# Reordered instruction queues in a one-core hybrid block (attention, experts, state-space mix): head, convolutions, output tail, and loads on two queues

## The chip, the cores and the metric

The kernel runs on one core of a Trainium2 chip. The metric is the device time of one execution in microseconds (us), taken over several runs. A core has five instruction queues that run side by side and meet only at semaphores: TensorE (PE in the profile, its weight loads PEld), VectorE (DVE), ScalarE (ACT), GpSimd (POOL) and SyncE (SP, which here issues DMAs). Each queue is worked off strictly in the order in which the program writes it, so an instruction that waits holds back everything behind it on its engine.

## The reference, cut to what matters

The input `x` is [4, 512, 128]. Four residual blocks follow one another:

```
x = x + attention(layernorm(x))            # 16 heads, relative positions, projection Wp, bias bp
x = x + experts(layernorm(x))              # 8 experts, argmax of the gate chooses one; adds the normed x too
x = x + mix(layernorm(x))                  # state-space mix, below
x = x + experts(layernorm(x))
```

and the mix, for each sequence, is

```
z, xBC, dt = split(u @ W_in)               # 256, 512 and 32 columns
xBC = silu(causal 4-tap convolution of xBC)
dt = softplus(dt + dt_bias);  A = -exp(A_log)
y = chunked scan of x, B, C with decays exp(cumulative sums of A*dt), 64 tokens in a chunk, 32 heads
y = layernorm(y * silu(z)) * norm_w + norm_b
out = y @ W_out
```

## The kernel before, in words

`project` and `attend` do the attention of all four sequences and leave the heads' outputs in `o_all`. The change touches only what follows, `mix` (line 798). All of `mix` is written as five blocks, one for each engine, and the order of the lines in a block is the order of the queue; there is no planner. Order between engines comes from `wait_ge` on semaphores.

**Head of the mix (once).** PE turns `o_all` of each sequence (`turn_o`, L1582), ACT copies it out (`turned_out`, L1395), PE multiplies it by Wp (`project`, L1590), DVE adds it to `x_all` (`project_in`, L1066). For the first two sequences DVE then computes mean and variance (`first_stats`, L1072 to L1076), ACT takes the square root (`first_deviation`, L1399), DVE makes scale and offset (`first_scale`, L1081 and L1083), and ACT applies them (`first_apply`, L1404). DVE also prepares weights (L1096 to L1100) and then raises `pass_ok` (L1104), which PE awaits before the first experts because their banks were in use.

**Two groups.** The rest is a loop over `g` in 0 and 1, with two sequences (`b`) of four 128-token tiles in each. In a group:

- *First experts.* PE turns the normed tiles (`turn(0, b)`, L1612), ACT copies them (`turned_copy`, L1420), PE computes gate scores (L1621) and eight expert units for a sequence (`experts`, L1640; a unit is one tile by four experts, two instructions in the trace). DVE finds the argmax (L1139 to L1147) and adds most units to `res` (`add_experts`, L1164, in three turns). Two units a sequence go another way: ACT weighs them (`weigh`, L1430) and GpSimd sums them into `res` (`add_weighed`, L1004 to L1008). Before either, GpSimd starts `res` from `x_all` and the normed tiles (`base(0, b)`, L991); for the second group that also waits until the store of the first group's output has left `res` (`out_ok`).
- *Convolutions.* Eight pairs `j` of sequence and 128-channel row. Six go through one matmul (`conv_in`, L1668), a first tap on ACT (`last_tap`, L1463), three taps on DVE (`tap`, L1189) and a silu on ACT (L1444). Two (`by_tensor`, j = 3 and 7) are done by PE with eight instructions (L1661) and a silu (L1441). In between lie the gates (`gate_in`, L1697, and `gate`, L1448) and the chain of `dt`: `dt_raw` (L1674), DVE steps that end with `dA` (L1239), PE's cumulative sums `sums_turned(b)` (L1682), which are then split into three bf16 parts by ACT and DVE in turn (`sum_high` L1452, `sum_rest` L1195, `sum_middle` L1456 and L1457, `sum_low` L1199). SP stores the parts to DRAM (L954), waits for that, and loads them back in another layout with four DMAs into `cum_s` (L957) and six into `cum_l` (L962). `sums(b)` (L1690) gives the chunk decays, whose Exp on ACT is L1503.
- *Tiles.* `log_decay(n)` (L1769) needs the loaded parts, ACT takes Exp (`decays`, L1512), DVE and GpSimd multiply by the scores (`mixed`), PE forms the states and outputs (`state_terms` L1779, `within` L1796, and so on), eight tiles in a pipeline.
- *Output tail.* Gated outputs are normed on DVE (`y_spread`, `y_apply`, L1330 and L1333), turned by PE (`y_turn`, L1846), copied by ACT (`y_turned_copy`, L1538), multiplied by W_out (`y_out`, L1870) and added to `res` (`add_out`, L1339). Then come the norm (L1110 to L1122), gate and experts of the last block, with the same division between DVE and ACT with GpSimd, and the store (L967).

The rule for what PE does between the convolutions of before is a loop with conditions; its core is

```
for j in range(1, J):
    if j > 1 and j in by_vector:
        conv_in(j)
    if j == 3:
        conv_in(by_tensor[0])
    if j == 6:
        conv_in(by_tensor[1])
    if j == 3:
        pe.wait_ge(dts_ok, g * DT_STEPS + DT_STEPS)
        sums_turned(0)
    ...
```

so that PE's order is gates, conv 2, conv 3, sums_turned(0), conv 4, sums_turned(1), conv 5, sums, conv 6, conv 7, then the turns of x and B (`x_down`, L1706, and `b_down`, L1711), then `log_decay(0)`.

## Time and profile before

| | |
|---|---|
| Median of 3 runs | 608.79 us (607.68 to 609.13) |
| Profiled execution, its own time | 604.95 us |
| Span of the profiled execution | 603.1 us |
| Mean granted TensorE clock | 0.953 of 2.4 GHz |
| PE busy | 519.4 us (86%) |
| DVE busy | 440.9 us (73%) |
| ACT busy | 345.0 us (57%) |
| POOL busy | 198.0 us (33%) |
| The mix in the span | from 339.4 us to the end |

Times in the profile are counted from the first instruction. The profiled execution took 1.85 us more than its span, and 3.84 us less than the median of the runs. The shares of busy time are averages over attention and mix; for this change they say little, because the mix is a sequence of short stages in which first one engine and then another ends last. A granted clock of 1.00 is 2.4 GHz, 0.50 is 1.2 GHz; a value between is a stretch that had both.

### The profile page before, as it was taken

What the parts mean: (1) busy time and instruction counts of PE and PEld (TensorE: products, weight loads), DVE (VectorE), ACT (ScalarE), POOL (GpSimd) and SP (SyncE); (2) the same over time, 40 slices, a digit from 0 to 9 for tenths busy, and PEclk for the clock granted to TensorE, in tenths of its full rate; (3) what the DMA queues carried; (4) which work ended last, traced back from release to release, by engine and by line L of the source; (5) the groups of instructions that cost most, each with busy time, mean ns of one, the idle gap of its engine ahead of it and who ended that gap; (6) DMA issues with size and microseconds to landing.
All of it is one profiled execution on the core that took longest, in us unless ns stands there. A gap on an engine that the chain in (4) does not pass through costs nothing. (4 is left out here: it accounts for less than half of the span.)

```text
span 603.1 us, 20781 instructions
## 1 busy us (share of the span) xinstructions
PE 519.4 (86%) x7916; PEld 342.0 (57%) x7916; DVE 440.9 (73%) x1635; ACT 345.0 (57%) x745; POOL 198.0 (33%) x193
## 2 busy tenths in 40 slices
PE   3607999999999999999999768878989988879886
PEld 2404666666666666676666644545656536446662
DVE  6623777767777777777776359887988888778867
ACT  2703666666676666667666443768754437587531
POOL 5006613233321223332220315005853440048623
PEclk9966999999999999999999879899998987999979
DMA  5787643344444334444410360010000100010001
GB/s 155 233 246 187 156 111 97 76 113 127 123 117 104 89 86 117 127 121 114 101 48 3 101 162 1 0 27 15 4 2 2 35 1 2 17 24 4 2 1 35
DMA packets 40062, 46.49 MB, mean 77 GB/s; under 512 B 7057, under 2 KB 31313, under 8 KB 40017
## 3 DMA queue, kind: packets, MB, share of 16 engines
q1 hardware_dynamic: 39252, 44.61, 28.2%
q10 hardware_dynamic: 765, 1.28, 0.6%
q8 instruction: 29, 0.48, 0.3%
q14 instruction: 16, 0.13, 0.1%
HBM read 38.66 MB, written 7.21 MB: 76 GB/s over the span
## 5 line engine op out<-in xcount | busy, mean ns | idle before, releaser
L717 PE MATMUL psum<-rel,qd 128*32 128x256 f32 (+9 forms) x2048 | 126.2, 348 | 19.7 <-DMA ks<-k_parts 19.7
L554 POOL TENSOR_TENSOR qd<-qr,cst 128x512 f32<-128x512 f32 (+1 forms) x32 | 76.2, 2382 | 166.6 <-DMA qr<-q_late 145.6
L757 PE MATMUL psum<-cst,pr 128*128 128x128 f32 x640 | 98.3, 284 | 0.4 <-ACT pr L662 0.4
L671 ACT ACTIVATE pt<-psum 128x128 f32<-128x128 f32 (+3 forms) x128 | 55.7, 435 | 69.5 <-PE psum L757 66.4
L757 PEld LDWEIGHTS psum<-cst,pr 128*128 128x128 f32 x640 | 67.7, 140 | 27.9 <-issue 24.2
L620 DVE COPY pt<-psum 128x128 f32<-128x128 f32 (+3 forms) x128 | 62.3, 487 | 19.7 <-PE psum L757 18.8
L717 PEld LDWEIGHTS psum<-rel,qd 128*32 128x32 f32 x2048 | 45.7, 111 | 49.4 <-issue 38.3
L614 DVE TENSOR_REDUCE negm<-psum 128x1 f32<-128x32 f32 (+9 forms) x160 | 52.5, 339 | 23.5 <-PE psum L736 14.4
L730 PE MATMUL psum<-ks,qs 96*32 96x32 bf16 (+15 forms) x1024 | 68.7, 283 | 0.0
L662 ACT ACTIVATE pr<-pr,negm 128x352 f32<-128x352 f32 (+2 forms) x96 | 58.9, 646 | 8.2 <-DVE negm L602 8.2
L1640 PE MATMUL psum<-ex_sb,c_xnT 128*128 128x512 f32 x128 | 60.9, 623 | 2.7 <-DVE res L1164 2.7
L665 ACT ACTIVATE pr<-psum,negm 128x32 f32<-128x32 f32 (+9 forms) x160 | 56.2, 404 | 4.7 <-DVE negm L614 3.9
L1164 DVE SCALAR_TENSOR_TENSOR res<-psum,onehot,res 128x128 f32<-128x128 f32 x192 | 51.7, 341 | 8.5 <-PE psum L1640 4.2
L771 PE MATMUL psum<-pt,vh 128*32 128x128 f32 x1280 | 48.0, 276 | 5.3 <-ACT pt L671 5.3
L602 DVE CUSTOM_DVE_ANT_0 pr<-psum,rr,negl 128x288 f32<-128x288 f32 x96 | 47.9, 511 | 2.1
L1030 POOL TENSOR_TENSOR lm<-lm,gm 128x1024 f32<-128x1024 f32 x16 | 37.7, 2358 | 16.6 <-ACT lm L1512 16.5
L678 ACT ACTIVATE rr<-psum 128x512 f32<-128x512 f32 x48 | 28.7, 597 | 22.6 <-PE psum L717 22.6
L1640 PEld LDWEIGHTS psum<-ex_sb,c_xnT 128*128 128x128 f32 x128 | 24.0, 197 | 30.5 <-issue 20.7
L730 PEld LDWEIGHTS psum<-ks,qs 96*32 96x32 bf16 x1024 | 30.7, 99 | 16.5 <-issue 0.7
L771 PEld LDWEIGHTS psum<-pt,vh 128*32 128x32 f32 x1280 | 32.2, 109 | 13.4 <-DVE pt L620 12.9
L736 PE MATMUL psum<-mneg,msel 128*32 128x32 bf16 x640 | 32.2, 181 | 0.0
L1430 ACT ACTIVATE weighed<-psum,onehot 128x128 f32<-128x128 f32 x64 | 17.4, 384 | 25.4 <-DVE onehot L1147 19.9
(192 smaller groups left out, 874.6 us busy)
## 6 DMA issues: line engine op xcount, KB each, us to landing
qr<-q_late SPq DMA_DIRECT2D x15, 768.0 KB, 6.7
rel<-in_relx SPq DMA_DIRECT2D x16, 272.0 KB, 5.7
qr<-q_late SPq DMA_DIRECT2D x15, 256.0 KB, 4.0
q_parts<-qpt SPq DMA_DIRECT2D x4, 768.0 KB, 5.0
cum_l<-in_head_sel SPq DMA_DIRECT2D x8, 384.0 KB, 7.9
qs<-q_parts SPq DMA_DIRECT2D x15, 192.0 KB
qs<-q_parts SPq DMA_DIRECT2D x15, 128.0 KB
k_parts<-kpt SPq DMA_DIRECT2D x12, 128.0 KB, 4.5
```

The source lines that it names most:

```text
L554: nc.gpsimd.tensor_tensor(qd[i][:, blocks, :].rearrange("p k (b a) -> p b k a", a=QB), qr[i][:, :, :].rearrange("p b (k a) -> p b k a", a= ...
L614: nc.vector.tensor_reduce(negm[:, m % STEPS:m % STEPS + 1], s_bank[m % S_BANKS][:, 0:(n + 1) * TQ], AX.X, ALU.max, negate=True).then_inc(m ...
L620: nc.vector.tensor_copy(pt[t][:, :, r, :], t_bank[m % T_BANKS][:, 0:(t + 1) * P].rearrange("p (j m) -> p j m", m=P)).then_inc(ev[0], 1)
L662: nc.scalar.activation(pr[n][:, 0:(n + 1) * TQ], pr[n][:, 0:(n + 1) * TQ], ACT.Exp, bias=negm[:, m % STEPS:m % STEPS + 1], scale=-1.0).the ...
L665: nc.scalar.activation(pr[n][:, 0:(n + 1) * TQ], s_bank[m % S_BANKS][:, 0:(n + 1) * TQ], ACT.Exp, bias=negm[:, m % STEPS:m % STEPS + 1]).t ...
L671: nc.scalar.activation(pt[t][:, :, r, :], t_bank[m % T_BANKS][:, 0:(t + 1) * P].rearrange("p (j m) -> p j m", m=P), ACT.Copy).then_inc(ev[ ...
L717: last = nc.tensor.matmul(to[row:row + 32, 0:hi - lo], qd[i][:, first // QB, 32 * c:32 * c + 32], rel[i][:, N - first + lo:N - first + hi] ...
L730: last = nc.tensor.matmul(s[row:row + 32, 0:w], qs[i][:, c, 2 * first:2 * first + 2 * QB], ks[i][:, c, 0:w], start=n >= WIDE, stop=n >= WI ...
L757: last = nc.tensor.transpose(t_bank[m % T_BANKS][:, j * P:(j + 1) * P], pr[n][:, j * P:(j + 1) * P], ident)
L771: last = nc.tensor.matmul(o_bank[VW * b:VW * b + VW, t * P:(t + 1) * P], vh[i][:, b * NT + j, :], keys[:, :, place(b), :], start=(j == 0), ...
L1164: nc.vector.scalar_tensor_tensor(out=res[:, n, :], in0=bank[2 + u % EX_BANKS][:, e * D:(e + 1) * D], scalar=onehot[:, n, k * E // 2 + e:k ...
L1640: nc.tensor.matmul(bank[2 + u % EX_BANKS], tile(n), w.ex[:, 4 * k:4 * k + 4, :].rearrange("p e d -> p (e d)"), start=True, stop=True).then ...
```

## The change

Only orders and one pair of load queues change; the arithmetic is the same. In the head, PE turns and projects two sequences at a time, DVE computes the first sequence's statistics before it adds the second projection, and adds projections 2 and 3 only after both first norms; ACT puts the first deviation, the first apply and the first copy of turned tiles ahead of the corresponding work of later sequences. In the first experts PE runs three units of sequence 0 before it turns sequence 1. GpSimd does `base(0, 0)`, `add_weighed(0, 0)`, `base(0, 1)`, `add_weighed(0, 1)` in place of both bases first. Between the convolutions the loops of PE, ACT and DVE are written out in a new order: PE has conv 2, conv 4, sums_turned(0), conv 3, conv 5, sums_turned(1), sums, conv 6, the turns of x and B, and conv 7 last. The reload of `cum_s` takes three DMAs of eight partitions in place of four of 24; for sequence 0 SP issues one of them and ACT two, after a wait for the store. `log_decay(0)` no longer stands behind the silu of conv 6, which moves to the next step, and `chunk_scores(1)` comes before `log_decay(1)`. In the tail `y_apply(1)` precedes `norm_stats(2, 0)` on DVE, the last two `y_turned_copy` precede `deviation(2, 0)` on ACT, and `y_out(3)` precedes `turn(2, 0)` on PE.

```diff
@@ -797,2 +797,6 @@
+def load_chunk_sums(engine, dst, parts, s):
+    return engine.dma_start(dst[8 * s:8 * s + 8, :, :], parts[SH * s:SH * (s + 1), :].rearrange("(m h) n -> h m n", h=8))
 def mix(nc, sem, psum, bank, cst, ident, eps, ones, o_all, x_all, w, w_ok, cum_parts, out):
@@ -855,3 +859,3 @@
 cum_k = [tmp(f"cum_k{b}", [3 * SH, N], bf16) for b in range(GB)]
-cum_s = [[tmp(f"cum_s{b}_{m}", [KD, N], bf16) for m in range(SH // 8)] for b in range(GB)]
+cum_s = [tmp(f"cum_s{b}", [KD, SH // 8, N], bf16) for b in range(GB)]
 cum_l = [tmp(f"cum_l{b}", [KD, NT, SH * CS], bf16) for b in range(GB)]
@@ -936,3 +940,3 @@
 SELECTORS = 16 * GB * (NT + SH // 8 - 1)
-SUM_LOADS = 16 * (SH // 8 + 6)
+SUM_LOADS = 16 * (3 + 6)
@@ -943,3 +947,3 @@
             for m in range(SH // 8):
-                sp.dma_start(cum_s[b][m][:, :], w.chunk_sel).then_inc(cs_in if m else out_ok[b], 16)
+                sp.dma_start(cum_s[b][:, m, :], w.chunk_sel).then_inc(cs_in if m else out_ok[b], 16)
         for b in range(GB):
@@ -955,4 +959,4 @@
                 sp.wait_ge(cst_ok, g * 16 * GB + 16 * b + 16)
-                for m in range(SH // 8):
-                    sp.dma_start(cum_s[b][m][0:24, :], cum_g[g][b].rearrange("(s h) n -> s h n", s=3)[:, 8 * m:8 * m + 8, :]).then_inc(cl_in[b], 16)
+                for s in range(3) if b else (0,):
+                    load_chunk_sums(sp, cum_s[b], cum_g[g][b], s).then_inc(cl_in[b], 16)
                 rows = cum_g[g][b].rearrange("(s h) (t c l) -> s c t h l", s=3, t=NT, c=2)
@@ -1038,3 +1042,2 @@
                 base(0, b)
-            for b in range(GB):
                 add_weighed(0, b)
@@ -1086,8 +1089,10 @@
         project_in(0)
-        for b in range(GB):
-            project_in(b + 1)
-            dve.wait_ge(pja_ok, b + 1)
-            first_stats(b, b, 0)
-            first_scale(b, b)
-        for b in range(GB + 1, NB):
+        dve.wait_ge(pja_ok, 1)
+        first_stats(0, 0, 0)
+        project_in(1)
+        dve.wait_ge(pja_ok, 2)
+        first_scale(0, 0)
+        first_stats(1, 1, 0)
+        first_scale(1, 1)
+        for b in range(GB, NB):
             project_in(b)
@@ -1252,21 +1257,24 @@
-            for j in range(J):
-                if j in by_vector:
-                    for k in range(1, TAPS):
-                        tap(j, k)
-                if j == 0:
-                    dt_step(0)
-                if j == 1:
-                    for i in range(1, DT_STEPS):
-                        dt_step(i)
-                if j == 2:
-                    sum_rest(0)
-                if j == 3:
-                    sum_low(0)
-                    sum_rest(1)
-                if j == 4:
-                    sum_low(1)
-                if j == J - 2:
-                    for p in range(GT // 4):
-                        x_dt(p)
+            def taps(j, lo=1, hi=TAPS):
+                for k in range(lo, hi):
+                    tap(j, k)
+            taps(0)
+            dt_step(0)
+            taps(1)
+            for i in range(1, DT_STEPS):
+                dt_step(i)
+            taps(2, 1, 3)
+            sum_rest(0)
+            taps(2, 3)
+            sum_low(0)
+            taps(4)
+            taps(5, 1, 3)
+            sum_rest(1)
+            taps(5, 3)
+            taps(6, 1, 3)
+            sum_low(1)
+            taps(6, 3)
+            for p in range(GT // 4):
+                x_dt(p)
@@ -1372,4 +1380,4 @@
             add_out(0)
-            norm_stats(2, 0)
             y_apply(1)
+            norm_stats(2, 0)
             norm_apply(2, 0)
@@ -1406,7 +1414,9 @@
-        for b in range(NB):
-            turned_out(b)
-        for b in range(GB):
-            first_deviation(b, b)
-            first_apply(b, b, 0)
+        turned_out(0)
+        turned_out(1)
+        first_deviation(0, 0)
+        turned_out(2)
+        turned_out(3)
+        first_apply(0, 0, 0)
+        first_deviation(1, 1)
         for g in range(G):
@@ -1432,4 +1442,6 @@
-            for b in range(1 if g else 0, GB):
-                turned_copy(0, b)
+            if g == 0:
+                turned_copy(0, 0)
+                first_apply(1, 1, 0)
+            turned_copy(0, 1)
             for b in range(GB):
@@ -1482,21 +1494,21 @@
                 gate(p)
-            for j in range(2, J):
-                if j in by_vector:
-                    last_tap(j)
-                if j == 4:
-                    sum_middle(0)
-                if j - 2 in by_vector:
-                    silu(j - 2)
-                if j == 3:
-                    sum_high(0)
-                    silu(by_tensor[0])
-                if j == 4:
-                    sum_high(1)
-                if j == 5:
-                    sum_middle(1)
-                if j == 6:
-                    silu(by_tensor[1])
-            for j in range(J - 2, J):
-                if j in by_vector:
-                    silu(j)
+            last_tap(2)
+            silu(0)
+            last_tap(4)
+            silu(1)
+            sum_high(0)
+            sum_middle(0)
+            silu(2)
+            last_tap(5)
+            act.wait_ge(cst_ok, g * 16 * GB + 16)
+            for s in range(1, 3):
+                load_chunk_sums(act, cum_s[0], cum_g[g][0], s).then_inc(cl_in[0], 16)
+            silu(by_tensor[0])
+            last_tap(6)
+            sum_high(1)
+            silu(4)
+            sum_middle(1)
+            silu(5)
+            silu(by_tensor[1])
+            silu(6)
             act.wait_ge(cu_ok, g * GB + GB)
@@ -1560,5 +1572,5 @@
                     first_deviation((g + 1) * GB + b, b)
-            deviation(2, 0)
             for p in range(GT // 4, GT // 2):
                 y_turned_copy(p)
+            deviation(2, 0)
             turned_copy(2, 0)
@@ -1593,7 +1605,7 @@
-        turn_o(0)
-        for b in range(NB):
-            if b + 1 < NB:
-                turn_o(b + 1)
+        for b in range(0, NB, 2):
+            turn_o(b)
+            turn_o(b + 1)
             project(b)
+            project(b + 1)
@@ -1645,6 +1657,7 @@
             gate_scores(0, 0)
-            turn(0, 1)
             if g == 0:
                 pe.wait_ge(pass_ok, 1)
-            experts(0, 0)
+            experts(0, 0, 0, 3)
+            turn(0, 1)
+            experts(0, 0, 3)
             gate_scores(0, 1)
@@ -1732,28 +1745,21 @@
             dt_raw(1)
-            for j in range(1, J):
-                if j > 1 and j in by_vector:
-                    conv_in(j)
-                if j == 3:
-                    conv_in(by_tensor[0])
-                if j == 6:
-                    conv_in(by_tensor[1])
-                if j == 3:
-                    pe.wait_ge(dts_ok, g * DT_STEPS + DT_STEPS)
-                    sums_turned(0)
-                if j == 4:
-                    sums_turned(1)
-                if j == 1:
-                    for p in range(GT // 2):
-                        gate_in(p)
-                if j == 5:
-                    pe.wait_ge(zc_ok, g * GT // 2 + GT // 2)
-                    for b in range(GB):
-                        sums(b)
-                if j == J - 2:
-                    pe.wait_ge(sl_ok, g * V + V // GB)
-                    pe.wait_ge(sp_ok, g * T + T // GB)
-                    for p in range(GT // 4):
-                        x_down(p)
-                    pe.wait_ge(cr_ok, g * GB + GB)
-                    b_down(0)
+            for p in range(GT // 2):
+                gate_in(p)
+            conv_in(2)
+            conv_in(4)
+            pe.wait_ge(dts_ok, g * DT_STEPS + DT_STEPS)
+            sums_turned(0)
+            conv_in(by_tensor[0])
+            conv_in(5)
+            sums_turned(1)
+            pe.wait_ge(zc_ok, g * GT // 2 + GT // 2)
+            for b in range(GB):
+                sums(b)
+            conv_in(6)
+            pe.wait_ge(sl_ok, g * V + V // GB)
+            for p in range(GT // 4):
+                x_down(p)
+            pe.wait_ge(cr_ok, g * GB + GB)
+            b_down(0)
+            conv_in(by_tensor[1])
@@ -1768,3 +1774,3 @@
                     for m in (2 * k, 2 * k + 1):
-                        last = nc.tensor.matmul(bank[D_BANK + m], cum_s[b][m][:, t * P:(t + 1) * P],
+                        last = nc.tensor.matmul(bank[D_BANK + m], cum_s[b][:, m, t * P:(t + 1) * P],
                                                 cum_l[b][:, t, m * 8 * CS:(m + 1) * 8 * CS], start=True, stop=True)
@@ -1818,5 +1824,3 @@
-            pe.wait_ge(sl_ok, g * V + V)
             pe.wait_ge(sp_ok, g * T + T)
-            pe.wait_ge(zc_ok, g * GT // 2 + GT // 2)
             pe.wait_ge(cvd_ok, (g * V + V) * (TAPS - 1))
@@ -1824,2 +1828,3 @@
             log_decay(0)
+            pe.wait_ge(sl_ok, g * V + V)
             pe.wait_ge(xd_ok, g * GT // 2 + 2)
@@ -1832,5 +1837,5 @@
             x_down(3)
-            log_decay(1)
             pe.wait_ge(xd_ok, g * GT // 2 + 3)
             chunk_scores(1)
+            log_decay(1)
             pe.wait_ge(bt_ok, g * 3 + 3)
@@ -1877,4 +1882,4 @@
             y_out(2)
-            turn(2, 0)
             y_out(3)
+            turn(2, 0)
             gate_scores(1, 0)
```

## Rows read from the trace of the kernel before

**Rows 1.** Timeline, head and first experts, group 0: start, us, engine, line, tiles, count [idle before].

```profile
343.68 0.69 DVE L1066 TENSOR_TENSOR x_all<-x_all,psum 128x512 f32<-128x512 f32 x1 [4.57 <-PE psum L1590]
...
346.46 0.87 DVE L1072 BATCH_NORM_STATS2 first_stats<-x_all 128x6 f32<-128x128 f32 x4
...
348.51 1.65 ACT L1404 ACTIVATE c_xn<-x_all,first_offset,first_rs 128x128 f32<-128x128 f32 x4 [0.44 <-DVE first_offset L1083]
...
350.24 1.27 POOL L991 TENSOR_TENSOR res<-x_all,c_xn 128x512 f32<-128x512 f32 x1 [4.84 <-ACT c_xn L1404]
...
353.74 1.88 PE L1621 MATMUL psum<-gate_sb,c_xnT 128*128 128x8 f32 x8 [2.87 <-ACT c_xnT L1420]
...
356.35 8.32 PE L1640 MATMUL psum<-ex_sb,c_xnT 128*128 128x512 f32 x16
...
360.47 2.17 ACT L1430 ACTIVATE weighed<-psum,onehot 128x128 f32<-128x128 f32 x8 [3.28 <-PE psum L1640]
...
365.31 5.40 PE L1640 MATMUL psum<-ex_sb,c_xnT 128*128 128x512 f32 x12
365.40 1.90 DVE L1164 SCALAR_TENSOR_TENSOR res<-psum,onehot,res 128x128 f32<-128x128 f32 x7 [0.25 <-POOL res L1008]
```

**Rows 2.** Busy time in a stretch of the head: PE, PEld, DVE, ACT, POOL, then PEclk.

```profile
353.00:357.00 4.00, 3.26 (x13) 2.96 (x14) 0.95 (x5) 1.09 (x3) 1.26 (x1) 0.50 0.83 208
```

**Rows 3.** Timeline, convolutions of group 0 and the first tile after them.

```profile
388.49 3.68 PE L1661 MATMUL psum<-c_xnT,taps_sb 128*128 128x512 f32 x8
...
388.69 0.78 ACT L1463 ACTIVATE xbc<-psum,cb_sb,cw_sb 128x512 f32<-128x512 f32 x1 [0.26 <-PE psum L1668]
...
391.12 0.43 DVE L1239 TENSOR_TENSOR dA<-dt,a_sb 128x256 f32<-128x256 f32 x1
...
392.11 1.06 PE L1682 MATMUL psum<-cst,dA 128*32 128x128 f32 x8
...
395.55 1.12 PE L1668 MATMUL psum<-c_xnT,win_sb 128*128 128x512 f32 x2
...
396.51 1.95 PE L1690 MATMUL psum<-dA,cst 128*128 128x128 f32 x16
...
398.65 2.98 SPq L957 DMA_DIRECT2D cum_s<-cum_parts  x4
...
401.67 3.92 SPq L962 DMA_DIRECT2D cum_l<-cum_parts  x6
...
408.13 1.02 PE L1769 MATMUL psum<-cum_l,cum_s 96*128 96x512 bf16 x4 [1.95 <-DMA cum_l<-cum_parts]
...
408.82 1.01 ACT L1512 ACTIVATE psum<-psum 128x1024 f32<-128x1024 f32 x1 [0.27 <-PE psum L1769]
...
414.12 1.13 PE L1779 MATMUL psum<-c_turned,bt 128*128 128x256 f32 x4
```

**Rows 4.** Timeline, the same chain of `dt` in group 1.

```profile
512.18 0.42 DVE L1239 TENSOR_TENSOR dA<-dt,a_sb 128x256 f32<-128x256 f32 x1
...
514.56 1.06 PE L1682 MATMUL psum<-cst,dA 128*32 128x128 f32 x8
...
536.97 1.13 PE L1779 MATMUL psum<-c_turned,bt 128*128 128x256 f32 x4
```

**Rows 5.** Timeline, first experts of group 1.

```profile
480.69 1.27 POOL L991 TENSOR_TENSOR res<-x_all,c_xn 128x512 f32<-128x512 f32 x1 [3.11 <-DMA out<-res]
...
485.55 1.91 DVE L1164 SCALAR_TENSOR_TENSOR res<-psum,onehot,res 128x128 f32<-128x128 f32 x7 [1.39 <-POOL res L1008]
...
491.69 3.46 PE L1640 MATMUL psum<-ex_sb,c_xnT 128*128 128x512 f32 x4 [2.08 <-DVE res L1164]
```

**Rows 6.** One line's instructions, the offset of the first norms: duration ns min/median/max.

```profile
L1083 DVE SCALAR_TENSOR_TENSOR first_offset<-first_mv,first_rs x4: 161/417/1249, 348.3 to 457.0; 128x4 f32<-128x4 f32 x4
```

**Rows 7.** Timeline of ACT near the start of the span: DMAs that ACT issued.

```profile
32.98 2.73 ACTq L242 DMA_DIRECT2D qr<-q_late  x3
```

**Rows 8.** Timeline, output tail of group 1: the addition of sequence 1's output.

```profile
581.51 0.69 DVE L1339 TENSOR_TENSOR res<-res,psum 128x512 f32<-128x512 f32 x1 [4.28 <-PE psum L1870]
```

4 lines of the change are left out of this document (2 added, 2 removed).

## The prediction

> **What bounds the kernel now.** The change leaves attention alone, so I read the chain of waits from 339 us on, then the timeline of all engines along it, then the granted clock by stretch. The chain shows that in each stage another engine ends last, so the sum has to be made stage by stage.
>
> In the head [rows 1] the reader should see one late copy. PE's gate scores start at 353.74 after 2.87 of idleness, waiting for ACT's copy of the turned sequence 0; that copy stood behind `first_apply` of sequence 1. The idle PE comes back at the lower of its two levels [rows 2]: 0.50 is 1.2 GHz. Gate scores take 1.88, and the first expert units more than the 0.90 that they take later (5.40 for 12 instructions, six units). ACT's weighing starts at 360.47, when unit three is done; GpSimd sums; at 365.40 DVE gets its last turn, and from there DVE has hardly a gap until the convolutions.
>
> In the convolutions [rows 3] the chain runs from `dA` (ends 391.55) over the cumulative sums to SP, which issues four loads in 2.98 and six in 3.92; they land at 408.0, 2.4 after the last issue ended, and `log_decay(0)` at 408.13 waited for them. In group 1 [rows 4] `dA` ends at 512.60 but `sums_turned(0)` starts only at 514.56, behind conv 3. In the first experts of group 1 [rows 5] GpSimd's second `base` waited 3.11 for the store of the output, and the weighed sums of sequence 0 stood behind it.
>
> **Head, once: 4.4 gained.** The first projection is added by 344.37, so the statistics (0.87, with the aggregates 1.3) can run from 344.3 and not from 346.46. ACT has the root at 345.9, then the two remaining copies of `o` (0.6 each, PE's turns are ready in time), and applies the norm from 347.1 to 348.75 in place of 348.51 to 350.16. PE turns by 349.7, ACT copies by 350.3, 3.4 earlier than before. The PE now has hardly a pause, so I take the upper level: gate scores about 0.95 (half of 1.88), to 351.3. The experts also need `pass_ok`, at the end of DVE's line: `first_scale(1)` at 349.05, two projections of 0.65 and weights of 0.75. Here a stall enters. The offset instruction of L1083 takes 161 ns at best but 1249 at most [rows 6], and its long cases lie beside GpSimd's `base`. The new offset would start at 349.25, inside `base(0, 0)` at 348.8 to 350.1, and I let it end with that; so `pass_ok` comes at 352.15 and not at 351.5.
>
> The Trainium skill (SBUF — State Buffer, section "Who interferes with whom") says that a DVE instruction with two SBUF inputs and a GpSimd instruction that reads SBUF exclude each other, the second waiting in full. Rows 6 agree, with 1249 ns against 161. Without that rule the head would gain 5.1 and the sum would be 0.7 larger.
>
> Three units of 0.90 end at 354.9, the turn of sequence 1 at 355.5, its copy at 356.1, and then ACT weighs: 360.47 minus 356.1 is 4.4. The sums and DVE's last turn keep their distance from that, so 365.40 becomes 361.0. `base(0, 1)` now stands behind the sums, 361.0 to 362.3; DVE wants it only after 1.9 of adding, 1.1 of argmax and 1.3 of statistics, so it costs nothing. Bounds: 5.1 without the stall; 2.7 if the first units stay at the lower level.
>
> **First experts of group 1: 0.6 gained.** The sums of sequence 0 no longer wait for the store. But the early units are a wait: the third needs a bank that DVE frees at 478.1, so the turn of sequence 1 ends 2.5 later than before at about 479.6, its copy at 480.3, and `weigh`, queued behind that copy on ACT, moves from 479.4 to 480.35. GpSimd ends at 485.1, against the 485.55 at which DVE went on [rows 5]: 0.4. Then the last two units: they waited 2.08 for DVE and ran 3.46, where two units at the upper level take 1.8. Now PE's six units end 0.6 later and DVE comes 0.4 earlier, so the pause is 1.0; if the clock holds, 0.6 more is gained. I take 0.6, between 0 and 1.4.
>
> **Convolutions: 0.3 lost in group 0, 1.5 gained in group 1.** I lay out the new queues from `dA` at 391.55, with the durations of [rows 3], starts of successive PE groups about 0.1 closer than these. PE: `sums_turned(0)` 391.6, conv 3 392.6, conv 5 396.2, `sums_turned(1)` 397.2, `sums` 398.2, conv 6 400.0 to 401.1. ACT: high part 392.7 to 393.3, middle parts 394.05 to 395.3; DVE's low part ends 396.0 (was 396.9). The store is issued at 396.05, lands 1.7 later, and SP needs 0.77 and 3.92 for seven loads: all is there at 404.85, 3.2 earlier than before. ACT's new wait for the store (over at 397.75) ends before `last_tap(5)` does, so it holds nothing back. ACT issues its two loads at 398.1; three issues of ACT took 2.73 elsewhere [rows 7], SP's take 0.75, so 1.5 to 1.8. Behind them stand a silu (0.7) and `last_tap(6)`, which can't start before 401.2, so the issues cost nothing; without that slack of 3.0 they would cost their 1.8. Sequence 1's loads (three and six on SP) land near 416 and are first read at the fifth tile, about 10 us later: nothing.
>
> But the loads are no longer last. `last_tap(6)` runs 401.2 to 401.9, the high part of sequence 1 to 402.5, DVE's rest to 403.2; PE, whose `b_down(0)` waits for that rest, goes on to conv 7 at 403.7 for 3.6; its silu ends at 408.05. That is when `log_decay(0)` may start: 408.13 before. So **the DMA part is worth nothing**: with the old four loads on SP all would land at 407.1, still in time. ACT is later: conv 6's silu ends at 408.5, the table load of 1.28 and the decay Exp of 0.6 follow, and `decays(0)` starts at 410.4 (was 408.82). Most of that is slack, which the turns, scores and `mixed(0)` of PE and DVE filled before. ACT's copy of B ends at 414.35, so the first `state_terms` starts at 414.4 (was 414.12): 0.3 lost. Two tiles later the recurrence on DVE and PE is last again and hides ACT's lag.
>
> From `dA` that is 22.85. In group 1 `dA` at 512.60 gives 535.45, and before it was 536.97, as `sums_turned(0)` was 1.9 late [rows 4]: 1.5. Bounds for the pair: PE now has nothing to do from 389.6 to 391.6 in group 0, and if it falls to its lower level there for 3.4, the path loses 1.7 (in group 1 the gates end late and fill that gap); if the loads decide after all, 3.2 and 4.9 are gained.
>
> **Output tails: 1.0 gained.** DVE norms the gated output 1.25 earlier, since the four statistics move behind it, and PE turns it 1.25 earlier; but `norm_apply(2, 0)` comes 0.7 later, and PE's work up to the gate scores (about 7 at the lower level) is the same. So the gate gains 0 to 0.6, I take 0.3 in group 0, where PE ends last from there. In group 1 DVE's and GpSimd's queues end last: `add_out(1)`, which idled 4.28 [rows 8], comes 1.4 earlier, and after units 5 to 8 of PE 0.7 remain. Bounds 0 and 1.5.
>
> The sum is 4.4 + 0.6 - 0.3 + 1.5 + 1.0 = 7.2. The profiled execution took 604.95, so it would take 597.75. That execution lies 3.84 below the median of the runs; I take the gain off the median, 608.79, and get 601.6.
>
> **Rivals.**
>
> *The loads decide.* If conv 7 and its silu come sooner than I lay out, both groups reach `log_decay(0)` when the loads land: 8.1 in place of 1.2, so 594.7. For it: that wait ends last now. Against: the silu of conv 7 needs a 3.6 conv that starts only behind the rest of sequence 1. Chance 0.10.
>
> *One place at the lower clock.* The head's units stay slow (2.7) or group 0's convolutions lose 1.7, other things as laid out: 5.5, so 603.3; with both, and nothing from tails and experts, 2.3, so 606.5. Against: PE paused as long before conv 6 of the old order, and the granted clock stayed up. Chance 0.20.
>
> *Slower: PE's path between the convolutions at the lower clock.* The new order puts PE on the path from `sums_turned(0)` to conv 7: 13.5 in each group at the upper level. Low level doubles it, so each us of a slow stretch costs half. The last two units of [rows 5] show it: 3.46 for 1.8 after an idle 2.08. It decides against the change once 18 us of the two paths are slow; with 20.4 it costs 10.2 and gives 611.8. Chance 0.10, as rows show such stretches but not on full queues.
>
> The Trainium skill (TensorE: Matmul & The Clock Gate, Part 1) calls the lower level the default that activity lifts. By that rule the denser head should be fast and the gap before `sums_turned(0)` is the danger; rows 2 and 5 agree with both halves.
>
> *No effect.* The head's early work only moves the wait to `pass_ok` and the first banks, and the ACT lag is not absorbed in the tiles (1.6 in each group): 608.79 - 2.7 + 3.2 - 1.0 = 608.3. Against: the order of banks leaves six units free. Chance 0.10.
>
> **Numbers.** A difference of 0.3% is about what a measurement of this kernel can tell. Forecast 0.50, loads 0.10, one slow place 0.20 are all faster: 0.80. No effect: 0.10. Slow path: 0.10. The forecast's own bounds are about 599 to 604. For 8 in 10 the range reaches over the slow place and most of the loads' case: 596 to 607.5.
>
> **What would show it.** ACT's first copy of turned tiles near 350 and weighing near 356; L1083 once about 0.8 long there; the granted clock near 1.00 at 353 to 357. In both groups the loads land before `log_decay(0)`, which follows the silu of L1441, and a conv by tensor directly before it on PE. I am wrong if `log_decay` still waits for a DMA, if ACT's issues delay `last_tap(6)`, or if first experts of group 0 start no earlier than 355.

## The result and the profile after

The changed kernel takes 599.51 us in the median of its runs (597.56 to 599.94), beside 608.23 for the kernel before: a ratio of 0.987, 95% interval 0.983 to 0.991, which is 5.7 to 10.1 us. The forecast was 601.6 and 7.2 us. The profiled execution after took 597.56 (span 595.8), 7.39 less than that of before.

The span alone does not say where that came from: attention, which nobody touched, ended 1.28 later in this execution. So every stage is counted from a mark of its own. The table holds differences of starts, worked out from the timelines of one profiled execution each; the later kernels are explained with their experiments. **Head**: from the first turn of `o` on TensorE to `norm_stats(1, 1)` of group 0. **Conv**: from the end of `dA` to `state_terms(0)`. **Tail and experts**: from the last `y_stats` of group 0 to `norm_stats(1, 1)` of group 1. **Last tail**: from the last `y_stats` of group 1 to the end of the span.

| kernel profiled | head | conv, group 0 | tail and experts | conv, group 1 | last tail |
|---|---|---|---|---|---|
| before | 36.83 | 22.57 | 47.09 | 24.36 | 31.33 |
| after | 31.22 | 24.19 | 45.54 | 22.52 | 29.95 |
| head_only | 33.69 | 23.76 | 47.28 | 23.10 | 30.81 |
| loads_only | 37.72 | 21.52 | 46.67 | 20.90 | 31.57 |
| loads_back | 33.67 | 22.53 | 45.99 | 22.53 | 28.96 |
| convs_back | 33.65 | 21.39 | 46.44 | 21.17 | 30.00 |
| sums_back | 32.74 | 24.17 | 45.87 | 22.52 | 29.77 |
| tail_back | 32.92 | 24.20 | 46.83 | 22.52 | 30.80 |
| conv7_early | 32.91 | 22.38 | 46.01 | 22.38 | 30.65 |
| both | 34.14 | 21.06 | 46.47 | 21.05 | 29.81 |
| conv_best | 33.67 | 19.27 | 45.93 | 20.36 | 29.93 |
| busy_head | 31.21 | 22.53 | 45.81 | 22.53 | 30.16 |
| base_later | 30.55 | 22.52 | 45.61 | 22.53 | 30.12 |
| all | 30.89 | 22.96 | 46.44 | 19.14 | 30.57 |

In this pair of profiles the head won 5.61, the convolutions lost 1.62 in group 0 and won 1.84 in group 1, the first tail with the next experts won 1.55, the last tail 1.38; the stretches between these marks lost 0.18. That is 8.58, less the 1.28 of attention.

The chain that ended last, by engine, from the pages of the kernel before and after: the waits for a DMA and the issues of SyncE (SPq), 2% each before, are gone from it.

```profile
PE 20%; DVE 9%; ACT 4%; POOL 4%; DMA 2%; SPq 2%; issue 2%; POOLq 0%; DVEq 0%; ACTq 0%
...
PE 18%; DVE 13%; ACT 5%; POOL 4%; issue 2%; DVEq 0%; POOLq 0%; ACTq 0%
```

The head after, from the timeline (start, duration, engine, line, tiles, count, idle before), in place of [rows 1]:

```profile
342.97 2.05 PE L1602 MATMUL psum<-wp_sb,c_turned 128*128 128x128 f32 x16 [1.19 <-ACT c_turned L1403]
...
349.09 1.27 POOL L995 TENSOR_TENSOR res<-x_all,c_xn 128x512 f32<-128x512 f32 x1 [2.41 <-ACT c_xn L1412]
349.44 0.93 DVE L1086 SCALAR_TENSOR_TENSOR first_offset<-first_mv,first_rs 128x4 f32<-128x4 f32 x1
350.02 0.60 ACT L1430 ACTIVATE c_xnT<-psum 128x512 f32<-128x512 f32 x1 [0.82 <-PE psum L1624]
...
350.67 1.06 PE L1633 MATMUL psum<-gate_sb,c_xnT 128*128 128x8 f32 x8 [0.69 <-ACT c_xnT L1430]
...
352.33 2.84 PE L1652 MATMUL psum<-ex_sb,c_xnT 128*128 128x512 f32 x6 [0.60 <-DVE c_spare L1109]
...
356.14 2.17 ACT L1440 ACTIVATE weighed<-psum,onehot 128x128 f32<-128x128 f32 x8
```

The copy of the turned sequence 0 comes at 350.02 (forecast near 350), the second offset ends with GpSimd's `base` (350.36), the last step before the experts follows at 352.19 (352.15), ScalarE weighs at 356.14 (356.1). These times agree only because two differences cancel. The forecast counted on from before, where the mix began at 339.44; here it began at 340.72, 1.28 later. Counted from the start of the mix, the last step comes at 11.47 (forecast 12.71) and the weighing at 15.42 (16.66): both are 1.24 early, which is what the head won beyond its forecast of 4.4. About 0.8 of it lies in the first projection: [rows 1] have its addition start 4.24 after the start of the mix, and here it starts at 3.45. The first eight matmuls of the projections took 1.95 before; here sixteen take 2.05.

The granted clock stayed up, where [rows 2] had 0.50, but fell in a later stretch (busy times of PE, PEld, DVE, ACT, POOL, then PEclk):

```profile
341.00:345.00 4.00, 2.81 (x26) 2.57 (x24) 0.80 (x2) 2.38 (x4) 4.00 (x6) 1.00 0.56 163
352.00:356.00 4.00, 3.67 (x12) 1.95 (x13) 3.12 (x16) 0.50 (x2) 0.00 (x0) 1.00 1.02 252
387.00:392.00 5.00, 4.73 (x13) 2.50 (x14) 3.92 (x7) 2.47 (x4) 0.00 (x0) 0.66 0.00 0
```

That third stretch is conv 3 of group 0, behind TensorE's new pause. The timeline after, of group 0 and then of group 1, in place of [rows 3, 4], with the last two expert units of group 1 [rows 5] and the last addition of the output [rows 8]:

```profile
387.27 1.06 PE L1695 MATMUL psum<-cst,dA 128*32 128x128 f32 x8 [2.10 <-DVE dA L1244]
388.26 5.37 PE L1674 MATMUL psum<-c_xnT,taps_sb 128*128 128x512 f32 x8
394.53 0.65 ACTq L799 DMA_DIRECT2D cum_s<-cum_parts  x2
400.86 3.59 PE L1674 MATMUL psum<-c_xnT,taps_sb 128*128 128x512 f32 x8
404.49 0.69 ACT L1453 ACTIVATE xbc<-psum,cb_sb 128x512 f32<-128x512 f32 x1 [2.21 <-PE psum L1674]
405.23 1.04 PE L1775 MATMUL psum<-cum_l,cum_s 96*128 96x512 bf16 x4 [0.78 <-ACT xbc L1453]
...
487.94 1.99 PE L1652 MATMUL psum<-ex_sb,c_xnT 128*128 128x512 f32 x4 [1.05 <-DVE res L1169]
...
508.41 1.06 PE L1695 MATMUL psum<-cst,dA 128*32 128x128 f32 x8 [0.96 <-DVE dA L1244]
509.40 3.69 PE L1674 MATMUL psum<-c_xnT,taps_sb 128*128 128x512 f32 x8
524.70 1.04 PE L1775 MATMUL psum<-cum_l,cum_s 96*128 96x512 bf16 x4 [0.78 <-ACT xbc L1453]
...
573.19 0.69 DVE L1347 TENSOR_TENSOR res<-res,psum 128x512 f32<-128x512 f32 x1 [1.09 <-PE psum L1875]
```

The same conv 3 takes 5.37 in group 0 and 3.69 in group 1, after pauses of 2.10 and 0.96. In both groups `log_decay(0)` now follows the silu of conv 7 (`L1453`) and no DMA. ScalarE's two loads were issued in 0.65. The last addition of the output waits 1.09 and not 4.28.

### The profile page after: what moved, and what is told of

Same layout as the page of the kernel before. It is cut to its first block and busy times, and to the rows that moved or that the text cites. A ratio compares the mean times of both kernels' runs of the same rounds, so it can differ in the third digit from the quotient of the medians.

```text
span 595.8 us, 20778 instructions
## 1 busy us (share of the span) xinstructions
PE 515.0 (86%) x7916; PEld 337.5 (57%) x7916; DVE 441.5 (74%) x1635; ACT 344.6 (58%) x745; POOL 197.9 (33%) x193
## 5 line engine op out<-in xcount | busy, mean ns | idle before, releaser
L717 PEld LDWEIGHTS psum<-rel,qd 128*32 128x32 f32 x2048 | 45.5, 110 | 49.7 <-issue 38.6
L614 DVE TENSOR_REDUCE negm<-psum 128x1 f32<-128x32 f32 (+9 forms) x160 | 52.6, 339 | 24.4 <-PE psum L736 15.5
L1652 PE MATMUL psum<-ex_sb,c_xnT 128*128 128x512 f32 x128 | 58.6, 600 | 3.0 <-DVE res L1169 2.4
L678 ACT ACTIVATE rr<-psum 128x512 f32<-128x512 f32 x48 | 28.7, 597 | 22.5 <-PE psum L717 22.5
L730 PEld LDWEIGHTS psum<-ks,qs 96*32 96x32 bf16 x1024 | 30.7, 99 | 17.5 <-issue 1.6
L1025 POOL TENSOR_TENSOR c_turned<-xd,dec 128x256 f32<-128x256 f32 x16 | 10.1, 631 | 59.7 <-ACT dec L1515 59.7
```

The lines of the kernel that those rows point to most:

```text
L614: nc.vector.tensor_reduce(negm[:, m % STEPS:m % STEPS + 1], s_bank[m % S_BANKS][:, 0:(n + 1) * TQ], AX.X, ALU.max, negate=True).then_inc(m ...
L717: last = nc.tensor.matmul(to[row:row + 32, 0:hi - lo], qd[i][:, first // QB, 32 * c:32 * c + 32], rel[i][:, N - first + lo:N - first + hi] ...
L730: last = nc.tensor.matmul(s[row:row + 32, 0:w], qs[i][:, c, 2 * first:2 * first + 2 * QB], ks[i][:, c, 0:w], start=n >= WIDE, stop=n >= WI ...
L1652: nc.tensor.matmul(bank[2 + u % EX_BANKS], tile(n), w.ex[:, 4 * k:4 * k + 4, :].rearrange("p e d -> p (e d)"), start=True, stop=True).then ...
```

## The experiments

Each ratio is to the kernel before, from runs on the same chip, with its 95% interval. The code is cut: most waits and all semaphore updates (`.then_inc`) are left out, and `...` stands for other lines.

**1. head_only**: the kernel before with the new order at the head on VectorE, ScalarE and TensorE alone.

```diff
-    for b in range(GB):
-        project_in(b + 1)
-        dve.wait_ge(pja_ok, b + 1)
-        first_stats(b, b, 0)
-        first_scale(b, b)
+    first_stats(0, 0, 0)
+    project_in(1)
+    first_scale(0, 0)
+    first_stats(1, 1, 0)
+    first_scale(1, 1)
...
-    experts(0, 0)
+    experts(0, 0, 0, 3)
+    turn(0, 1)
+    experts(0, 0, 3)
```

> The kernel before with the changed order at the head of the mix alone (VectorE, ScalarE and TensorE, and the first experts in two parts); loads, convolutions, tails and GpSimd as before. Theory: the head is worth 5.6 us in the profile after, and the split of the first experts may add up to 1.1 in group 1, if it and not GpSimd's order made that, so the median is 5 to 7 us under the kernel before's 608.2, at 601 to 603. Rival, that the loads made a large part of the 8.7 us: then under 4 us here, at over 604. What separates them is also the stretch from the start of the mix to the first norm_stats(1, 1), 36.9 us before and 31.3 after (profiled rows): the theory wants about 31.3 here.

602.34 us, 0.990 (0.988 to 0.993): the theory's 601 to 603. But the profile shows a head of 33.69, not 31.3, so the theory's own mark was missed. Experiment 3 shows where such a difference lies.

**2. loads_only**: the kernel before with three loads for four, two of them on ScalarE.

```diff
-    for m in range(SH // 8):
-        sp.dma_start(cum_s[b][m][0:24, :], cum_g[g][b].rearrange("(s h) n -> s h n", s=3)[:, 8 * m:8 * m + 8, :])
+    for s in range(3) if b else (0,):
+        load_chunk_sums(sp, cum_s[b], cum_g[g][b], s)
...
     if j == 5:
         sum_middle(1)
+        act.wait_ge(cst_ok, g * 16 * GB + 16)
+        for s in range(1, 3):
+            load_chunk_sums(act, cum_s[0], cum_g[g][0], s)
```

> The kernel before with the loads alone changed: three for four, two of them on ScalarE's queue behind its wait for the store, put after sum_middle(1). Theory: log_decay(0) gets its rows earlier, but then waits for the silu of convolution 7 and for ScalarE's decays, so it is worth 0 to 0.5 us a group and the median stays within 0.3% of 608.2 (607 to 609). Rival, the loads decide (3.2 + 4.9 us in the two groups): 600 us. In the profile the row of log_decay(0), released by a DMA at 408.13 before, should name ScalarE or VectorE as its releaser and begin less than 0.5 us earlier, counted from the end of dA.

603.23 us in the median of ten runs between 598.42 and 610.42, 0.990 (0.985 to 0.994). The theory is wrong: the loads alone win clearly more than 0.3%. In the profile the conv stages take 21.52 and 20.90, where the old loads took 22.57 to 24.36 in the two profiles that have them with the old order (before and head_only). From the timeline, `log_decay(0)` of both groups and the two `state_terms(0)`:

```profile
403.90 3.96 SPq L966 DMA_DIRECT2D cum_l<-cum_parts  x6
...
411.62 1.04 PE L1776 MATMUL psum<-cum_l,cum_s 96*128 96x512 bf16 x4 [0.51 <-ACT xbc L1448]
417.65 1.13 PE L1786 MATMUL psum<-c_turned,bt 128*128 128x256 f32 x4
...
531.40 1.04 PE L1776 MATMUL psum<-cum_l,cum_s 96*128 96x512 bf16 x4 [0.51 <-ACT xbc L1448]
537.43 1.13 PE L1786 MATMUL psum<-c_turned,bt 128*128 128x256 f32 x4
```

The releaser is ScalarE, as expected, but the start is 15.5 and 14.9 after the end of `dA`, where it was 16.6 and 18.4 (before) and 17.0 and 16.7 (head_only). `state_terms(0)` follows `log_decay(0)` by 6.03 in both groups, and by 5.99 in both before [rows 3]: it moves with the start of `log_decay(0)`, whose wait holds up the whole queue of TensorE behind it (turns, scores, `b_down(1)`), not with ScalarE's decays, whose first Exp stands 17.25 after `dA` here and 17.27 before, in group 0. In head_only the distance is 6.78 and 6.43, as the turns behind `log_decay(0)` ran slower there.

The Trainium skill (DMA: Bandwidth & Descriptors, section "Issuing engines are not separate DMA queues") says that starting DMAs on several engines saves only the issue time, usually small beside the DMA. Here the issue time was the larger part: SyncE's ten issues took 6.9 [rows 3], and the rows were in 2.4 after the last one ended. With the new loads SyncE's seven issues took 4.3, which saves 2.65. Most of that need not come from the second queue: for sequence 1 SyncE alone issues all nine of the new loads in 4.88 (in this profile), so by estimate the new shape saves 2.1 and ScalarE's queue 0.6. No run has the new shape on one queue for sequence 0, so this split is not shown.

**3. loads_back**: the kernel after with the four old loads on SyncE.

```diff
-    for s in range(3) if b else (0,):
-        load_chunk_sums(sp, cum_s[b], cum_g[g][b], s)
+    for m in range(SH // 8):
+        sp.dma_start(cum_s[b][0:24, m, :], cum_g[g][b].rearrange("(s h) n -> s h n", s=3)[:, 8 * m:8 * m + 8, :])
...
-    act.wait_ge(cst_ok, g * 16 * GB + 16)
-    for s in range(1, 3):
-        load_chunk_sums(act, cum_s[0], cum_g[g][0], s)
```

> The kernel after with SyncE's four loads of the sums per sequence as before, and none on ScalarE's queue; all orders stay. Theory: with the new order log_decay(0) waits for the silu of convolution 7, and four loads on one queue land at about 2 us or less before or after that; the median stays within 0.3% of the kernel after's 599.5 (598 to 601). Rival, two queues are needed for the new order: log_decay(0) is released by a DMA and comes 1 to 3 us later in each group, 602 to 606 us.

600.52 us, 0.987 (0.981 to 0.993): no difference from the kernel after that can be measured. The conv stages are 22.53 in both groups; the kernel after had 22.52 where its clock stayed up. In group 0 a DMA was still the last to release `log_decay(0)`, in group 1 the silu. So the new order of the convolutions does not need the new loads; the old order gains from them. The profile also shows why that late DMA cost nothing: `log_decay(0)` came 16.85 and 16.34 after `dA`, but ScalarE's first Exp of the decays 18.62 and 18.61, its copy of B ended at 22.44 and 22.43, and `state_terms(0)` started 0.1 later. In the new order ScalarE's queue, with the silu of conv 7 in it, sets the end of the stage, as the prediction had it. This profile also shows the usual head. Timeline, then granted clock:

```profile
344.33 3.33 PE L1599 MATMUL psum<-wp_sb,c_turned 128*128 128x128 f32 x16 [1.19 <-ACT c_turned L1403]
...
354.44 4.54 PE L1649 MATMUL psum<-ex_sb,c_xnT 128*128 128x512 f32 x6 [0.61 <-DVE c_spare L1109]
...
408.55 1.02 PE L1772 MATMUL psum<-cum_l,cum_s 96*128 96x512 bf16 x4 [1.28 <-DMA cum_l<-cum_parts]
...
527.96 1.04 PE L1772 MATMUL psum<-cum_l,cum_s 96*128 96x512 bf16 x4 [0.78 <-ACT xbc L1453]
```

```profile
344.00:349.00 5.00, 4.57 (x24) 4.33 (x24) 2.85 (x14) 1.56 (x5) 4.06 (x5) 0.66 0.78 227
354.00:359.00 5.00, 4.56 (x8) 1.91 (x9) 2.94 (x16) 0.26 (x1) 0.00 (x0) 0.66 1.05 245
```

With the same order and the same pauses before them (1.19 and 0.61; 1.19 and 0.60 after), the first projections took 3.33 here and 2.05 after, the first six matmuls of the experts 4.54 and 2.84: 2.98 together, at a granted clock of 0.66 in these stretches. That is more than the 2.45 by which the heads differ.

**4. convs_back**: the kernel after with the old order between the convolutions (the loops over `j` on VectorE, ScalarE and TensorE, and the waits around `log_decay`), loads on two queues.

```diff
-    conv_in(2)
-    conv_in(4)
-    pe.wait_ge(dts_ok, g * DT_STEPS + DT_STEPS)
-    sums_turned(0)
-    conv_in(by_tensor[0])
...
+    for j in range(1, J):
+        if j > 1 and j in by_vector:
+            conv_in(j)
+        if j == 3:
+            conv_in(by_tensor[0])
...
+            sums_turned(0)
```

> The kernel after with the order between the convolutions (VectorE, ScalarE, TensorE, with the two waits and the two pieces around log_decay) as before; loads on two queues, head, tails and GpSimd as after. Theory: the profile after lost 1.6 us in group 0 (convolution 3 at the lower clock, 5.4 us for 3.6) and won 1.9 in group 1; putting the order back should win about 1.3 to 1.6 and lose 1.4 to 1.9, so the median is within 0.3% to 0.4% of 599.5 (598 to 602). Rival, the order is worth 3 us as a whole (the low clock in group 0 was an accident of one profile): 602 to 604.

597.56 us, 0.981 (0.974 to 0.988). The rival, that the order is worth 3 us, is out. The theory placed the median about right (598 to 602), but not the stages: 21.39 and 21.17, where no profile of the change's own order has less than 22.5. `log_decay(0)` starts 15.4 and 15.2 after `dA`; with the new order 16.3, where the clock holds. So by the stages the new order took back more than half of what the loads had won. By time the 2 us between this kernel and the kernel after are not clear of noise, as the intervals overlap.

**5. both and 6. conv7_early**: conv7_early moves convolution 6 ahead of the sums, convolution 7 ahead of `b_down(0)` and its wait, and the high part of sequence 1 ahead of `last_tap(6)`; both also runs two taps of convolution 3 in the pause before `sums_turned(0)`.

```diff
     conv_in(4)
+    pe.wait_ge(zc_ok, g * GT // 2 + GT // 2)
+    conv_taps(by_tensor[0], 0, 2)
     pe.wait_ge(dts_ok, g * DT_STEPS + DT_STEPS)
     sums_turned(0)
-    conv_in(by_tensor[0])
+    conv_taps(by_tensor[0], 2, TAPS)
     conv_in(5)
     sums_turned(1)
+    conv_in(6)
...
-    conv_in(6)
...
+    conv_in(by_tensor[1])
     pe.wait_ge(cr_ok, g * GB + GB)
     b_down(0)
-    conv_in(by_tensor[1])
...
-    last_tap(6)
     sum_high(1)
+    last_tap(6)
```

The first two lines added and `conv_taps` are in both alone.

> The kernel after with its convolutions laid out anew: two of the four taps of convolution 3 run in TensorE's pause before sums_turned(0); convolution 6 comes before the sums and convolution 7 before b_down(0) and its wait; ScalarE copies the high part of sequence 1 before last_tap(6). So far log_decay(0) began 16.3 us after dA in the new order (bound by the silu of convolution 7), 15.2 in the old order with the new loads, and 16.6 to 17 in the old order with the old loads; state_terms(0) follows log_decay(0) at 5.7 to 6.2 us. Theory: TensorE's queue behind log_decay(0) sets state_terms(0), and with the silu of convolution 7 some 3 us earlier log_decay(0) begins 13 to 14 us after dA, so each group wins 2 to 3 us against the kernel after and 1 to 2 against its variant with the old order: median 594 to 596. Rival, ScalarE's decays(0), 20.3 us after dA in the profile after, sets state_terms(0) and takes little from this: under 1 us a group, 598 to 599.

> The kernel after with convolutions 6 and 7 and the high part of sequence 1 moved forward, as in the kernel with both changes, but with convolution 3 whole behind the wait for dA. Theory: about half of what both give, log_decay(0) at 14.7 to 15.3 us after dA, as convolution 3 still stands wholly behind dA; median 596.5 to 598. If it gives as much as both, TensorE's pause is no cost; if nothing, convolution 7 isn't what log_decay(0) waits for.

both: 597.12 us, 0.982 (0.979 to 0.984); conv7_early: 597.86 us, 0.983 (0.980 to 0.986). The time of conv7_early is in its range, but its mark was missed: `log_decay(0)` starts 16.2 after `dA` in both groups, not 14.7 to 15.3, as conv 3 was slow in both. Filling the pause did its work: conv 3 took 5.39 and 5.38 in the two groups of conv7_early, and 1.88 plus 1.98 in both. But `log_decay(0)` starts 14.9 after `dA`, not 13 to 14, and the median missed 594 to 596. The rival of both, that ScalarE's decays leave under 1 us a group, has the stages against it: they are 1.5 shorter than the 22.5 of the new order at the upper level. The timeline of both shows what held it (group 0):

```profile
398.07 0.71 ACTq L799 DMA_DIRECT2D cum_s<-cum_parts  x2
...
398.75 1.12 PE L1689 MATMUL psum<-c_xnT,win_sb 128*128 128x512 f32 x2 [1.60 <-DVE xbc L1194]
...
398.83 0.69 ACT L1453 ACTIVATE xbc<-psum,cb_sb 128x512 f32<-128x512 f32 x1 [1.86 <-DMA cum_parts<-cum_k]
```

Once its cover was gone, ScalarE's wait for the store held the silu of conv 3 for 1.86, and the high part behind it; conv 6, moved forward, waited 1.60 for VectorE.

**7. conv_best**: both, with these two places mended.

```diff
-    act.wait_ge(cst_ok, g * 16 * GB + 16)
-    for s in range(1, 3):
-        load_chunk_sums(act, cum_s[0], cum_g[g][0], s)
     silu(by_tensor[0])
     sum_high(1)
+    act.wait_ge(cst_ok, g * 16 * GB + 16)
+    for s in range(1, 3):
+        load_chunk_sums(act, cum_s[0], cum_g[g][0], s)
     last_tap(6)
...
     sums_turned(1)
+    for p in range(GT // 4):
+        x_down(p)
+    sums(0)
     conv_in(6)
-    for b in range(GB):
-        sums(b)
-    for p in range(GT // 4):
-        x_down(p)
     conv_in(by_tensor[1])
     b_down(0)
+    sums(1)
```

> The kernel with convolution 3 split and convolution 7 early, changed in two places that its profile shows: ScalarE's wait for the store held the silu of convolution 3 and the high part for 1.9 us, so the wait and its two loads now stand behind them; TensorE idled 1.6 before convolution 6, so x_down and the sums of sequence 0 stand there, and the sums of sequence 1 after b_down(0). Theory: log_decay(0) from 15 us after dA to 13.5, state_terms(0) from 21.1 to 19.5 to 20, in both groups; median 594 to 595.5. Rival, VectorE is now the bound (its taps and sums hardly paused): under 0.5 us a group, 596 to 597.

594.11 us, 0.980 (0.975 to 0.985), conv stages 19.27 and 20.36. As expected, though with its interval as wide as that it can't be told from convs_back by time; by the stages it can. `log_decay(0)` now waits for VectorE's product of x and dt:

```profile
404.02 1.02 PE L1785 MATMUL psum<-cum_l,cum_s 96*128 96x512 bf16 x4 [0.95 <-DVE xd L1210]
```

**8. sums_back**: the kernel after with GpSimd's old order.

```diff
     for b in range(GB):
         base(0, b)
+    for b in range(GB):
         add_weighed(0, b)
```

> The kernel after with GpSimd's order as before (both base instructions of a group, then both weighed sums). Theory: the head loses nothing, the first experts of group 1 lose 0.4 to 1.1 (GpSimd's second base waits 3.1 for the store of the output, and the sums of sequence 0 stand behind it), so the median stays within 0.3% of 599.5 (599 to 601.5). Rival, the weighed sums stand on the path of both groups: 1 us and more in each, over 601.5, and the stretch from the start of the mix to norm_stats(1, 1) of group 0 longer than the 31.2 to 33.7 of the new order.

599.70 us, 0.989 (0.985 to 0.993): as expected, not measurable (tail and experts 45.87 for 45.54). The second `base` waits for the store again, but the last two expert units run at the upper level all the same (timeline, group 1; [rows 5] had 3.46 behind 2.08):

```profile
478.95 1.27 POOL L995 TENSOR_TENSOR res<-x_all,c_xn 128x512 f32<-128x512 f32 x1 [3.12 <-DMA out<-res]
...
489.76 1.98 PE L1653 MATMUL psum<-ex_sb,c_xnT 128*128 128x512 f32 x4 [1.45 <-DVE res L1170]
```

**9. tail_back**: the kernel after with the old order of the output tail.

```diff
-    y_apply(1)
     norm_stats(2, 0)
+    y_apply(1)
...
-    y_out(3)
     turn(2, 0)
+    y_out(3)
```

(and on ScalarE `deviation(2, 0)` before the last copies of `y`.)

> The kernel after with the output tail's order as before on VectorE, ScalarE and TensorE. Theory of the prediction: 1.0 lost in both tails together (0 to 1.5), the median at 600 to 601. By the profile after it would be 1.8: 601.3. Rival, the tail's order is worth nothing, and the profiled difference came from the clock: 599 to 600, with the stretch from the last y_stats of group 1 to the end at the 29.0 to 30.0 of the new order.

601.72 us, 0.991 (0.988 to 0.995): 2.2 above the kernel after, with intervals that overlap. Last tail 30.80 for 29.95, tail and experts 46.83 for 45.54. The rival that it is worth nothing has the stages against it: in all four profiles with the old tail both are longer than in any of the ten with the new one, if only by 0.15 and 0.20 at the nearest.

**10. busy_head**: the kernel after with four extra matmuls, which nothing reads, in TensorE's pauses.

```diff
     turn_o(b + 1)
+    keep_busy(7, 256 if b else 512)
     project(b)
...
     turn(0, 0)
+    keep_busy(3, 256)
     gate_scores(0, 0)
+    keep_busy(3, 256)
     pe.wait_ge(pass_ok, 1)
```

> The kernel after with four extra matmuls of weights in TensorE's pauses at the head of the mix (512 columns before the first projection, 256 before the third, before the first gate scores and before the first expert units), into banks that nothing reads; they add work and leave out none. So far the head took 32.7 to 34.1 us in seven profiles with the new order and 31.2 in that of the kernel after alone, where the granted clock stayed at 1.00. Theory: the pauses are what lets the clock fall there, so with them filled the head takes 31.2 to 31.8, projections 2.05 and first units 2.84 to 2.9, and the median is 1 to 2 us under the kernel after's 599.5: 597.5 to 598.5. Rival, the clock falls for what came before the mix: the head still takes 33 or more, and the extra matmuls cost up to 0.5: 599.5 to 600.5.

595.62 us, 0.983 (0.979 to 0.987): below the expected 597.5 to 598.5, but the interval overlaps that of the kernel after. The head takes 31.21, projections and units as in the quick profile (timeline, then granted clock):

```profile
341.75 2.05 PE L1602 MATMUL psum<-wp_sb,c_turned 128*128 128x128 f32 x16 [0.33 <-ACT c_turned L1403]
...
351.11 2.84 PE L1656 MATMUL psum<-ex_sb,c_xnT 128*128 128x512 f32 x6
```

```profile
339.00:344.00 5.00, 4.17 (x30) 3.37 (x31) 1.19 (x5) 2.67 (x5) 4.54 (x6) 1.00 0.53 143
350.00:354.00 4.00, 3.94 (x15) 2.05 (x15) 3.12 (x16) 0.93 (x3) 0.00 (x0) 1.00 1.03 264
```

The Trainium skill (TensorE: Matmul & The Clock Gate, Part 1) says that activity lifts the clock from its lower level. Both profiles with filled pauses (this one and the last experiment's) have a quick head; of the ten with open pauses two have (after, base_later). That fits, but two profiles don't prove it: the first projections were quick, 2.05, in five of the ten too.

**11. base_later**: the kernel after with GpSimd's first `base` held until both offsets are done.

```diff
     pool.wait_ge(x0_ok, (g * GB + b + 1) * NT)
+    if g == 0 and b == 0:
+        pool.wait_ge(off0_ok, 2)
```

> The kernel after with GpSimd's first base instruction held until both offset instructions of VectorE are done. Theory, that GpSimd's instruction on SBUF keeps a VectorE instruction with two SBUF inputs waiting: the second offset takes 0.16 us in place of 0.93, and the step on which the first expert units wait comes up to 0.7 us earlier against the start of the mix, unless the base instruction then meets one of VectorE's projections. Rival, the offset's length has another cause (a wait inside): it stays near 0.9.

One run, 597.37 us. From the timeline:

```profile
351.17 0.16 DVE L1088 SCALAR_TENSOR_TENSOR first_offset<-first_mv,first_rs 128x4 f32<-128x4 f32 x1
351.47 1.27 POOL L997 TENSOR_TENSOR res<-x_all,c_xn 128x512 f32<-128x512 f32 x1 [3.06 <-ACT c_xn L1414]
...
353.25 0.06 DVE L1111 MEMSET c_spare<- 1x1 f32 x1
353.39 2.84 PE L1654 MATMUL psum<-ex_sb,c_xnT 128*128 128x512 f32 x6
```

The offset takes 0.16 for 0.93, the last step before the units comes 10.80 after the start of the mix and not 11.47, and the head is 30.55 for 31.22: 0.67 each time. The rule of the Trainium skill (SBUF — State Buffer, section "Who interferes with whom") that the prediction leaned on agrees with this, and so does the 0.7 that the prediction gave it. It is one execution, but up to the offset its steps stand as far from the start of the mix as those of the kernel after, within 0.02.

**12. all**: conv_best, busy_head and base_later in one.

> The kernel after with all three: the convolutions laid out anew (convolution 3 split, 6 and 7 early, ScalarE's wait for the store later), TensorE's pauses at the head filled with four extra matmuls, GpSimd's first base held until both offsets are done. Theory, the three act in different stages and add: the head 30.5 to 31, each conv stage 19.3 to 20.4 from dA to state_terms(0), so 589 to 592 in the median, under both kernels. Rival, a faster head or conv stage is given back in the next one (a lower clock, a wait for the output's store): 593 or more.

590.94 us, 0.973 (0.969 to 0.977): it beats both kernels. The head is 30.89 and conv of group 1 19.14. In group 0 conv took 22.96, as the store of sequence 0 landed late (timeline):

```profile
391.15 0.32 SPq L958 DMA_DIRECT2D cum_parts<-cum_k  x1
394.91 0.29 SPq L799 DMA_DIRECT2D cum_s<-cum_parts  x1
...
402.03 1.55 PE L1793 MATMUL psum<-cum_l,cum_s 96*128 96x512 bf16 x4 [2.58 <-DMA cum_l<-cum_parts]
```

SyncE's wait for the store lasted 3.76 from its issue, where it was 1.70 in conv_best. With convolutions this quick a late store is no longer hidden. In group 1 the store took 1.72 and `log_decay(0)` waited for VectorE's product, as in conv_best.

## Why the prediction came out, and where not

The total was forecast within 2.1 us and the sign was right. That it came so near is in part luck, because errors cancel: in the pair of profiles the head won 1.2 more than its term, the tails with the first experts 1.3 more, and the convolutions of group 0 lost 1.3 more. The steps fared differently.

- **Head, 4.4 forecast.** The steps came in the order that was laid out. The size mixed two levels of the clock: the first projection was taken over from before at the lower level (granted clock 0.54), the gate scores and units were put at the upper one. No profile of the new head has a slow first projection and quick units. Where both were quick the head takes 31.22, where only the projections were (sums_back, tail_back, conv7_early) 32.7 to 32.9, and where both were slow 33.65 to 34.14; laid out was 32.43. "The PE now has hardly a pause, so I take the upper level" failed: of the nine profiles with the new head and neither filled pauses nor a held `base`, eight take 32.7 to 34.1, the middle one of all nine 33.65. That is 3.2 under the head of before and 4.1 under that of loads_only. The bounds, 2.7 to 5.1, hold these. The 5.61 of the first profile pair lies outside them and holds luck with the clock. By time head_only alone is 5.8 (4.1 to 7.5) better, more than its stages show; why is open, as only one execution of each kernel has stages.
- **Loads, 0 forecast.** Right for the change as a whole (loads_back), for the stated reason: the silu of conv 7 and ScalarE's work behind it come last. But it was the new order that brought this silu so late. In the old order the silu was done and only the loads were late; there they are worth 1.1 and 3.5 against the stages of before, or about 2.2 each against the mean of before and head_only, 23.4. The failed step is "the DMA part is worth nothing": it took the new order as the yardstick and did not ask what each part would do alone. One issue of the new shape, put at 0.77, took 0.29.
- **Order of the convolutions, −0.3 and +1.5 forecast, −1.62 and +1.84 in the pair.** The bound of 1.7 lost to a slow stretch behind the pause came true in group 0: conv 3 took 5.37, and 5.22 and 5.37 in sums_back and tail_back (stages 24.17, 24.20), but 3.7 in loads_back, busy_head and base_later (22.5). The pause before it tells these apart (last section). With the clock up, the stage of 22.5 is near the 22.85 laid out. The 1.84 of group 1 was measured against a stage of before that was late itself, as `sums_turned(0)` stood behind conv 3 [rows 4]: 24.36 beside head_only's 23.10. Against the old order with the new loads (20.9 to 21.5 in four stages, 21.2 in the mean) this order loses 1.3 per group with the clock up, and 3.0 in group 0 with it down.
- **First experts and tails, 0.6 and 1.0 forecast.** Together 1.6; the pair shows 2.93. Tail and experts took 46.7 to 47.3 in the four profiles with the old tail, 45.5 to 46.5 with the new; last tail 30.8 to 31.6 against 29.0 to 30.7. So the tails were mis-sized low: tail_back loses 0.85 in the last one alone, 2.2 by time. GpSimd's order, priced at 0.4, was worth nothing that could be measured; the two last units at the upper level came without it.
- **The stall at the offset** was right in place and size. **ScalarE's issues**, forecast at 1.5 to 1.8 and hidden, took 0.65; hidden they were, as `last_tap(6)` waited for TensorE.
- **Rivals.** "One place at the lower clock" is what eight of nine profiles of the new head show, and three of six of the change's own order in group 0; the time came out better all the same. "The loads decide" is true of the old order only. "Slower" (611.8) and "No effect" (608.3) are out by time. The sum for both slow places with nothing from tails and experts is 2.2, not 2.3.
